# Router weights spread by DMA and multiplied with the turned h late in VectorE's step; setup loads on two queues

**Profiler page.** The page is one execution under the profiler, slowest core; times in us unless marked ns, Lnnn a source line. Parts: engine busy times, 40 slices in busy tenths (PEclk is TensorE's granted clock), DMA queues, the critical chain, the costliest instruction groups (busy, mean ns, idle before and its releaser), DMA issues.

```text
span 2007.6 us, 53196 instructions
## 1 busy us (share of the span) xinstructions
PE 1696.0 (84%) x15277; PEld 1307.1 (65%) x15277; DVE 1422.8 (71%) x4591; ACT 1165.6 (58%) x3374; POOL 1014.8 (51%) x1504
## 2 busy tenths in 40 slices
PE   3976999980028887689999999999999999999996
PEld 2875888870017776566766777776767776677763
DVE  2787888866891112678888888888888888888762
ACT  2866888860003332346666666666676666666754
POOL 3222333330004443526667776676766677666564
PEclk9997999985558998589999999999999999999999
DMA  5000000000005463111011111011110011110000
GB/s 184 14 20 16 21 22 25 22 23 11 11 13 68 91 81 54 34 21 23 19 20 24 24 24 23 17 23 24 24 24 20 19 24 24 24 21 18 13 5 7
DMA packets 91187, 58.81 MB, mean 29 GB/s; under 512 B 16768, under 2 KB 82688, under 8 KB 91136
## 3 DMA queue, kind: packets, MB, share of 16 engines
q1 hardware_dynamic: 84480, 44.57, 7.6%
q0 software_dynamic: 6656, 13.64, 6.7%
HBM read 44.28 MB, written 13.89 MB: 29 GB/s over the span
## 4 chain that ended last, share of the span: by engine, by line
PE 52%; DVE 16%; ACT 13%; issue 7%; DVEq 4%; DMA 3%; POOL 2%; SPq 1%; ACTq 0%; POOLq 0%
PE psP L1605 13%; PE psO L1447 11%; ACT arena L1339 9%; PE psR L1439 7%; DVE xsT L1095 4%; PE psS L1567 3%; PE psS L1679 3%; PE psS L1431 2%; ACT pT L1236 2%; DVEq L1198 2%; DVE arena L937 2%; PE psR L1577 2%; DMA rows_in<-h_rows,token 2%; PE psO L1577 2%; PE psP L1500 1%
## 5 line engine op out<-in xcount | busy, mean ns | idle before, releaser
L1605 PE MATMUL psP<-w,xsT 128*128 128x384 f16 x3072 | 542.0, 327 | 2.3 <-DVE aoT L1217 1.1
L1605 PEld LDWEIGHTS psP<-w,xsT 128*128 128x128 f16 x3072 | 298.1, 98 | 187.2 <-issue 2.1
L713 POOL TENSOR_TENSOR arena<-arena 128x512 f32<-128x512 f32 x192 | 339.4, 1768 | 35.4 <-POOL arena L713 20.8
L1339 ACT ACTIVATE arena<-psS,rwz 128x128 f32<-128x128 f32 x1024 | 278.8, 402 | 70.3 <-PE psS L1679 64.3
L1447 PE MATMUL psO<-vx,pT 128*64 128x18 f32 x4096 | 241.6, 215 | 1.2 <-ACT pT L1236 1.2
L1447 PEld LDWEIGHTS psO<-vx,pT 128*64 128x64 f32 x4096 | 228.7, 141 | 5.1 <-issue 1.5
L1236 ACT COPY pT<-psR 128x512 f32<-128x512 f32 x256 | 151.8, 593 | 137.2 <-PE psR L1439 136.8
L659 POOL DMA_INDIRECT rows_in<-h_rows,token x80 | 75.7, 946 | 242.2 <-DVE token L1054 144.3
L1439 PE MATMUL psR<-ident,es 128*128 128x128 f32 x1024 | 170.8, 291 | 32.2 <-DVE aoT L1217 17.5
L777 DVE TENSOR_REDUCE mx<-psS 128x16 f32<-128x1024 f32 x128 | 156.8, 1225 | 35.0 <-issue 15.5
L1679 PE MATMUL psS<-wo,aoT 128*128 128x512 f16 x768 | 178.5, 383 | 0.9 <-DVE aoT L1217 0.9
(11 more groups left out here) (300 smaller groups left out, 3277.9 us busy)
## 6 DMA issues: line engine op xcount, KB each, us to landing
ctok<-in_ctx_dram SPq DMA_DIRECT2D x128, 64.0 KB, 1.8
vdup<-in_ctx_dram SPq DMA_DIRECT2D x128, 64.0 KB, 3.0
expert_rows<-rows_out SPq DMA_DIRECT2D x40, 128.0 KB, 1.9
h_rows<-hres SPq DMA_DIRECT2D x32, 128.0 KB, 1.8
arena<-in_L_ffn_W_dram SPq DMA_DIRECT2D x16, 256.0 KB, 4.1
out_dram<-result SPq DMA_DIRECT2D x64, 64.0 KB, 2.3
fetched<-expert_rows,fetch_row POOLq DMA_INDIRECT x128, 3.6
rows_in<-h_rows,token POOLq DMA_INDIRECT x80, 4.1
```

Of the source, the lines that this page charges most:

```text
L713: pool.tensor_tensor(z[:, 0:4, :], z[:, 0:4, :], z[:, 4 * c:4 * c + 4, :], ALU.add).then_inc(z_half, 1)
L1339: w = act.activation(z[:, e, :], psS[:, c, (e % 4) * DM:(e % 4 + 1) * DM], ACT.Copy, scale=rwz[:, off % 2, e:e + 1])
L1605: w = pe.matmul(psP[:, 0:3 * DM], xsT[:, buffer, x_part, e, :], w16[:, w_part, e, :], start=(e == 0 and part == 0), stop=(e == E1 - 1 and ...
```

**Timings so far.**

| what | value |
|---|---|
| time before, median of 3 | 2010.67 us (2003.56 to 2010.88) |
| profiled execution | 2009.47 us |
| its span | 2007.6 us |
| TensorE matmul busy | 1696.0 us (84%) |
| VectorE busy | 1422.8 us (71%) |
| ScalarE busy | 1165.6 us (58%) |
| GpSimd busy | 1014.8 us (51%) |
| 1400 to 1600 us: TensorE, VectorE, ScalarE, GpSimd busy | 196.3, 162.1, 135.7, 138.5 us |

**Task.**

```python
x = x + tanh(g_xattn[1]) * xattn(layernorm(x), ctx, ctx)      # 16 heads, banded mask
h = layernorm(x)
logits = l2norm(h) @ l2norm(sim, 0) - sigmoid(gates)          # 16 experts
rw = softmax(where(mask > 0, relu(logits), -inf))
q = einsum('btc,ech,bte->bth', h, q_proj, rw)                 # k and v in the same way
attn = softmax(causal(q @ k.T / sqrt(128)))
out = einsum('bth,ehc,bte->btc', attn @ v, o_proj, rw)
x = x + tanh(g_ffn[1]) * out
```

**Change tried.** The router weights of a tile, 128 x 16 numbers, are stored to DRAM and read back with a DMA that gives all 2048 numbers to every partition (`rw_all`). VectorE multiplies them with the turned h (`hT`), so that the shares come out turned; the multiply now stands behind the normalisations, just ahead of the low halves. TensorE's transposes of the shares are gone, and ScalarE and VectorE make the two halves from `xs` in SBUF. The second merge moves ahead of the low half of `aoT`, TensorE's wait for `aoT` moves behind the first four transposes of the probabilities, and GpSimd's combine stands inside its step, one step earlier. At the start the small loads are issued from two queues, and the expert weights are loaded in 13 pieces between the context tiles.

```diff
-SUM_LAG = 6
+SUM_LAG = 5
...
+        rw_d = nc.dram_tensor("router_weights", [T, P * E1], F32, kind="Internal").ap()
         hn = sb("hn", [P, DM])
-        hT = sb("hT", [P, P])
+        hT = sb("hT", [P, 2, P])
...
         wqkv = hres[:, T - 3 * E1:T, :].rearrange("p (e t) d -> p e t d", t=3)
         wo32 = arena[:, 0:E1 * DM].rearrange("p (e d) -> p e d", e=E1)
         wo16 = sb("wo16", [P, 2, E1, DM], F16)
-        xs = part(0, E1, DM)
+        xs = part(0, E1, P)
+        rw_all = part(2, P, E1)
...
@@ -462,9 +466,9 @@
 
             for s in LOOPED:
                 sp.sem_inc(s, C)
-            for dst, src in LOADS:
+            sp.dma_start(xres[:, 0:4, :], x_d[:, 0:4, :]).then_inc(x_in, 16)
+            for dst, src in LOADS[0::2]:
                 sp.dma_start(dst, src).then_inc(loads, 16)
-            sp.dma_start(xres[:, 0:4, :], x_d[:, 0:4, :]).then_inc(x_in, 16)
...
             sp.wait_ge(x_in, 16)
             sp.dma_start(xres[:, 4:T, :], x_d[:, 4:T, :]).then_inc(x_in, 16)
-            for e3, w in enumerate((q_proj, k_proj, v_proj)):
-                sp.dma_start(wqkv[:, :, e3, :], w.rearrange("e c h -> c e h")).then_inc(w32_in, 16)
-            sp.dma_start(wo32, o_proj.rearrange("e h c -> h e c")).then_inc(w32_in, 16)
+
...
             LATE = 4
-            for k in range(LATE):
-                for j in range(2):
-                    load_ctx(None, 2 * k + 2 + j)
+            PIECES = [(wqkv[:, e:e + 4, t, :], w.rearrange("e c h -> c e h")[:, e:e + 4])
+                      for e in range(0, E1, 4) for t, w in enumerate((q_proj, k_proj, v_proj))]
+            PIECES.append((wo32, o_proj.rearrange("e h c -> h e c")))
+            for i in range(2 * LATE):
+                load_ctx(None, i + 2)
+                for dst, src in PIECES[2 * i:2 * i + 2]:
+                    sp.dma_start(dst, src).then_inc(w32_in, 16)
...
+            def store_weights(k, off):
+
+                i = number(k, off)
+                after(sp, rw_s, i + 1)
+                sp.sem_inc(seen, 1)
+                sp.dma_start(weights_row(k, off).rearrange("o (p e) -> (o p) e", e=E1), tile(rw, k, off)).then_inc(rw_out, 16)
+
+            def spread_weights(k, off):
+
+                i = number(k, off)
+                after(sp, rw_out, i * 16 + 16)
+                sp.sem_inc(seen, 1)
+                after(sp, xs_s, i)
+                sp.sem_inc(seen, 1)
+                sp.dma_start(rw_all, weights_row(k, off).rearrange("o (p e) -> o p e", e=E1).broadcast_to([P, P, E1])).then_inc(rw_in, 16)
+
             def step(k, off):
+                if k is not None or 0 <= off - 2 < T:
+                    store_weights(k, off - 2)
                 if k is not None or 0 <= off + 3 < T:
                     load_ctx2(k, off + 3)
+                if k is not None or 0 <= off - 2 < T:
+                    spread_weights(k, off - 2)
...
                     pool.tensor_tensor(xt, xt, moen[:, :], ALU.add).then_inc(x2_s, 1)
+
+            def step_late(k, off):
+                n = number(k, off)
                 if k is not None or 0 <= off < T:
-                    after(pool, h_norm, T + n + 1)
-                    pool.sem_inc(taken, 1)
-                    pool.tensor_copy(tile(hres, k, off), hn[:, :]).then_inc(h_kept, 1)
+                    after(pool, squares_s, n + 1)
+
+                    after(pool, lg_s, T + n)
+                    pool.tensor_tensor(norm[:, :], squares[:, :], powr[:, 0:1], ALU.pow).then_inc(norm_s, 1)
                 if k is not None or 0 <= off + 6 < T:
                     fetch(k, off + 6)
-                if k is not None or 0 <= off < T:
...
             def step_both(k, off):
 
+                if k is not None or off <= T + 1:
+                    step(k, off)
                 if k is not None or 0 <= off - SUM_LAG < T:
                     combine(k, off - SUM_LAG)
                 if k is not None or off <= T + 1:
-                    step(k, off)
+                    step_late(k, off)
...
-            def weigh(k, off):
+            def make_shares(k, off):
 
                 i = number(k, off)
-                after(dve, xsT_p, i * 4)
-                after(dve, h_kept, T + i + 1)
-                dve.tensor_tensor(xs[:, :, :], tile(hres, k, off).unsqueeze(1).broadcast_to([P, E1, DM]),
-                                  tile(rw, k, off).unsqueeze(2).broadcast_to([P, E1, DM]), ALU.mult).then_inc(xs_s, 1)
+                after(dve, rw_in, i * 16 + 16)
+                after(dve, hT_s, T + i + 1)
+                after(dve, xsT_s, i * 4)
+                dve.scalar_tensor_tensor(xs, rw_all.rearrange("p t e -> p e t"), SHARE,
+                                         hT[:, off % 2, :].unsqueeze(1).broadcast_to([P, E1, P]), ALU.mult, ALU.mult).then_inc(xs_s, 1)
 
             def keep_low_shares(i, buffer, c):
 
                 after(dve, xsT_s, i * 4 + c + 1)
-                dve.scalar_tensor_tensor(xsT[:, buffer, 1, 4 * c:4 * c + 4, :].rearrange("p e t -> p (e t)"), psS[:, c, :], SHARE,
-                                         xsT[:, buffer, 0, 4 * c:4 * c + 4, :].rearrange("p e t -> p (e t)"),
-                                         ALU.mult, ALU.subtract).then_inc(xsT_lo, 1)
+                dve.tensor_tensor(xsT[:, buffer, 1, 4 * c:4 * c + 4, :], xs[:, 4 * c:4 * c + 4, :],
+                                  xsT[:, buffer, 0, 4 * c:4 * c + 4, :], ALU.subtract).then_inc(xsT_lo, 1)
 
             def step(k, off):
                 n = number(k, off)
@@ -1106,13 +1139,11 @@
                 if has(1):
                     maxima(T + n + 1)
                 dve.drain()
+                if has(3):
+
+                    after(dve, x2_s, 2 * n + 8)
                 if has(1):
                     shift_scores(T + n + 1, (off + 1) % 2)
-                if has(3):
-
-                    after(dve, x2_s, 2 * n + 8)
-                if has(1 - E_LAG):
-                    weigh(k, off - E_LAG + 1)
                 dve.drain()
                 if has(3):
                     dve.bn_stats(stats[:, 1, :], tile(xres, k, off + 3))
...
                     dve.tensor_scalar(hn[:, :], x3, mv[:, 2, 0:1], root[:, 2:3], ALU.subtract, ALU.mult).then_inc(h_norm, 1)
                 if has(3):
                     after(dve, xc_ps, T + n + 3)
                     dve.tensor_scalar(xn[:, :], tile(xres, k, off + 3), mv[:, 1, 0:1], root[:, 1:2],
                                       ALU.subtract, ALU.mult).then_inc(x_norm, 1)
                 if has(1 - E_LAG):
+                    make_shares(k, off - E_LAG + 1)
+                dve.drain()
+                if has(1 - E_LAG):
                     for c in range(4):
                         keep_low_shares(m + 1, (off + 1 - E_LAG) % 2, c)
                 dve.drain()
@@ -1203,7 +1236,7 @@
                     dve.tensor_tensor_reduce(hsq[:, :], hn[:, :], hn[:, :], 1.0, 1e-12, ALU.mult, ALU.add, squares[:, 0:1]).then_inc(squares_s, 1)
                 dve.drain()
                 if has(-1):
-                    dve.tensor_scalar(tile(rw, k, off - 1), gpr[:, :], grec[:, 0:1], None, ALU.mult)
+                    dve.tensor_scalar(tile(rw, k, off - 1), gpr[:, :], grec[:, 0:1], None, ALU.mult).then_inc(rw_s, 1)
...
                     dve.drain()
+                if has(5):
+                    dve.scalar_tensor_tensor(moe2[:, :], fetched[:, j, 1, :], gt[:, 1:2], moe[:, :], ALU.mult, ALU.add).then_inc(merged, 1)
                 if has(-1 - E_LAG):
 
                     after(dve, ao_s, m)
                     dve.scalar_tensor_tensor(aoT[:, 1, :], psT[:, 0:P], ao_scale[:, 0:1], aoT[:, 0, :],
                                              ALU.mult, ALU.subtract).then_inc(ao_lo, 1)
-                if has(5):
-                    dve.scalar_tensor_tensor(moe2[:, :], fetched[:, j, 1, :], gt[:, 1:2], moe[:, :], ALU.mult, ALU.add).then_inc(merged, 1)
                 dve.drain()
...
         @block.scalar
         def _(act):
+            for dst, src in LOADS[1::2]:
+                act.dma_start(dst, src).then_inc(loads, 16)
             act.wait_ge(loads, 16 * len(LOADS))
...
-            def evacuate_shares(i, buffer, c):
-                after(act, xsT_p, i * 4 + c + 1)
+            def keep_high_shares(i, buffer, c):
+                after(act, xs_s, i + 1)
 
                 after(act, qkv_p, i - 1)
-                act.activation(xsT[:, buffer, 0, 4 * c:4 * c + 4, :].rearrange("p e t -> p (e t)"), psS[:, c, :], ACT.Copy,
-                               scale=SHARE).then_inc(xsT_s, 1)
+                act.copy(xsT[:, buffer, 0, 4 * c:4 * c + 4, :], xs[:, 4 * c:4 * c + 4, :]).then_inc(xsT_s, 1)
...
                 if has(-1):
-                    after(act, lg_p, T + n - 1)
-                    act.copy(hT[:, :], psT[:, 3 * P:4 * P]).then_inc(hT_s, 1)
+                    after(act, lg_p, T + n - 2)
+                    after(act, xs_s, n - 2)
+                    act.copy(hT[:, (off - 1) % 2, :], psT[:, 3 * P:4 * P]).then_inc(hT_s, 1)
...
```

(61 more changed lines are left out.)

**Outcome.** Run time went up by 27.8%.

The changed kernel took 2567.95 us (2564.14 to 2570.15, 4 runs), the kernel before 2009.93 us beside it; the ratio is 1.278, 95% interval 1.275 to 1.281. It is slower by 558 us, where 150 were forecast. The profiled execution's span is 2568.4 us.

What follows compares the result with a forecast made beforehand. It took TensorE and an equally long VectorE loop to bound the last stage: 20.4 us a step against 17.7, 2.7 x 60 = 162 us more, 12 us back at the start; 2160 us, range 2090 to 2225.

Steps and rivals of the forecast that it cites:

- The direction and the loop: Last stage: TensorE and a loop through VectorE and `aoT` both take 17.7 us; slower kernel, chance 0.89.
- TensorE's relief by 16 transposes: Last stage: about 2.0 us a step off TensorE; rival that it counts in full, 1879 us, chance of faster 0.08.
- the sum: One step of the last stage: 7.65 less 0.65, plus 9.9, 2.5, 0.75, 0.35 and 0.12; 20.6, perhaps 20.4 us.
- Low halves of the shares: VectorE's late part, last stage: slightly cheaper when read from SBUF, may give 0.2 us a step back.
- The multiply: VectorE, last stage: 2.5 us leaves the front, where VectorE waits, and 2.5 us is added ahead of `aoT`.
- TensorE's part of the loop: Last stage, probability transposes to end of value products: 7.65 us, less 0.65 for four transposes run ahead of the wait.
- ScalarE's first high copy and its handover: Last stage, between value products and `aoT`: adds 0.75 us a step.
- the second merge: VectorE, last stage (L1220): now precedes `aoT` and adds 0.35 us a step.
- The start and the broadcast: Kernel start: loads in pieces from two queues save 12 us; each step's 1 MB broadcast lands before the multiply.

**Why the prediction was wrong.**

**The direction and the loop were right.** The prediction said that value products, VectorE's late part, the low half of `aoT`, and TensorE back to the value products close a loop of 17.7 us, that the share multiply moves from a wait into this loop, and that TensorE's relief by 16 transposes does not shorten it. The changed kernel's chain of waits is this loop, and TensorE waits 548 us in all for `aoT`. With the multiply alone moved back to the front of VectorE's step, where it used the weights of the tile before, the kernel took 2346 us instead of 2568. In one point the loop before was read too simply: its chain leaves the value products over three output products, ScalarE's weighting of the outputs and its last high half of the shares (L1679, L1339, L1328), and VectorE waited for that high half only 0.8 us in 11 steps, so that two ways of the same length ran there side by side.

**The step that failed is the sum: 20.4 us a step, measured 27.3.** Three terms carry it.

- *Low halves of the shares.* The four took 2.5 us before, and "slightly cheaper, read from SBUF" was the expectation, so 2.3; they took 5.8. They stand beside GpSimd's combine, which the change had moved there, and the additions of the one and the subtractions of the other slow each other. With GpSimd's combine put back ahead of the rest of its step and one step later, and nothing else changed, they took 0.69 us each and the kernel 2369 us. This is the largest miss, 3.5 us a step. The Trainium skill, GPSIMD Engine Reference, section Specifications, says that GpSimd's SBUF interfaces are shared with VectorE and names instructions with two SBUF inputs as those that contend; the traces agree (1.45 against 0.69 us). The prediction left the diff's move of the combine out of the sum.
- *The multiply.* 2.5 us was taken from the multiply before, which has the same size; it took 3.86. It reads the weights with a step of 16 elements. With the same instruction reading them in the order in which they lie (and so pairing them differently from the reference) it took 2.56 us. By the Trainium skill, Vector Engine (DVE) Microarchitecture Reference, section Measured stream behaviour on trn2, one source that hops 4 KiB at every element costs 1.73 ns a column against 1.05 with all contiguous, an estimate from these figures of 3.5 against 2.2 us for 2048. The step here is 64 bytes and not 4 KiB; the traces agree in kind, with 3.86 and 2.56 us.
- *TensorE's part of the loop.* 7.0 us was expected, 9.0 measured. The prediction had TensorE idle in each step and did not ask what its clock does then. It idled 9.7 us, the granted clock fell to 0.5, which is 1.2 of 2.4 GHz, and the first projection took 3.37 us instead of 1.95 and the three transposes ahead of it 0.9 instead of 0.3. With the idle time filled by transposes that nothing reads the clock stayed at 1.00 and the kernel took 2469 us.

Added to 20.4 these are 3.5, 1.35 and 2.0 us, 27.3 together: the whole miss. The other terms held: 0.75 us for ScalarE's first high copy and its handover came out at 0.7, and 0.35 for the second merge at 0.3.

**The main cause of the 558 us** is that VectorE's late part, which lies in the loop, grew from 9.9 to 18.2 us a step: 3.9 for the multiply, 3.4 for low halves slowed by GpSimd, and 1.0 for the hand-over to ScalarE and the second merge together. TensorE's half clock adds 2.0 us, and the four transposes of the probabilities, now ahead of the wait, give 0.65 back; that is the turn of 27.3 us in place of 17.7. Undone one at a time, the multiply's place, GpSimd's order and the half clock gave 222, 199 and 99 us. With the multiply in front and read in order, and GpSimd's old order, the kernel took 2143 us, still 134 more than before. There TensorE's clock halved in every second turn only, and in the other turn, 2.2 us longer than before at full clock, the chain ran through GpSimd's combine and ScalarE's weighting of the outputs; how much each of the two costs stays open.

**The start and the broadcast** came out nearly as said: 12 us were forecast, the second tile's value products began 12.3 us earlier and the last stage 9.9, and the broadcast of 1 MB landed in time, 5.9 us after its issue.

**The loop is not the only way through VectorE's late part.** With `aoT` made ahead of the low halves the kernel took 2467 us, where some 2290 would follow if the loop through `aoT` alone set the step. In the trace of that run the same late part of VectorE's step also holds up the next row maxima, the exponentials and the copy of `qkT` behind them.

**What to carry to other kernels.**

When an operation moves from a wait to another place, price it there: which engine now runs beside it, how it strides through its sources, and whether a loop passes through that place. Relief for the busiest engine bought nothing here, where a loop of the same length passed through another engine, and the idle time that opened on it cost the matmul clock as well. Look for a second dependence through the same stretch before expecting much from cutting one.

**What the runs showed of the hardware.**

An addition of 128x512 on GpSimd and a subtraction of the same size on VectorE with both inputs in SBUF slow each other unevenly: 1.27 to 1.50 us for GpSimd, 0.69 to 1.45 us for VectorE. Beside the multiply of 3.85 us, GpSimd's small addition (L724, 128x128) took 3.5 us and ended 0.3 us behind it; beside the multiply of 2.56 us it took 2.3, and in the kernel before, with no multiply beside it, 0.45. A scalar_tensor_tensor of 128x2048 in float32 took 2.56 us with both sources read in order and 3.86 with one read at a step of 16 elements. TensorE's clock fell to 1.2 GHz in idle stretches of 3.15 us as in those of 9.7 us, and in the shorter case the slow stretch afterwards was the longer one: the first projection took 4.05 against 3.58 us. The stretches of 3.15 us are those of the kernel with the multiply in front and read in order and GpSimd's old order; there they alternate with stretches of 2.33 us, behind which the clock was 2.4 GHz and the projection took 2.12 us.
